# Scatters of a two-layer graph network: rows added to a zeroed table in place of plain writes

## The chip, the cores and the metric

One core of one Trainium2 chip. The metric is the device time of one execution in microseconds (us). A run before and a run after are told from each other by the median of several executions.

## What is computed

Two layers of a relational graph convolution with batch norm stand on a residual path. `x` has 50000 nodes of 128 features, there are 50000 edges with 128 features each and one of 8 types, and the edges come sorted by their destination `dst`. Cut to what matters:

```python
h = jnp.maximum(_layernorm(x, axis=-1), 0.0)
for l in range(2):
    m = jax.nn.relu(h[src] + xe)
    seg = etype * n + dst
    sums = jax.ops.segment_sum(m, seg, num_segments=R * n)
    cnt = jax.ops.segment_sum(jnp.ones((m.shape[0],), m.dtype), seg, num_segments=R * n)
    mean = sums / jnp.maximum(cnt, 1.0)[:, None]
    out = jnp.einsum('rnd,rdo->no', mean.reshape(R, n, -1), w)
    h = _batch_norm(out + h @ rt + b)      # relu after the first layer
x = x + h
```

Per layer, then: the row of each edge's source is gathered, the edge's features are added, the message is multiplied with the weight of the edge's type, and the products of all edges of one destination are summed into that node's row.

## The kernel before

**Tiles.** The 50000 edges are cut into NT = 394 tiles of 127 edges (a tile's partition 0 carries the running sum from the tile before). Up to four tiles that lie NG = 99 tiles apart make a group, so that each layer has 99 groups and four streams of edges side by side. In each layer one group after the other goes through this line of work:

- GpSimd (POOL) gathers 128 rows for each tile by an indirect DMA into the ring `hb` (`gather`, L684 to L690). Layer 0 reads `x`, layer 1 reads `h1_rows`.
- VectorE (DVE) and ScalarE (ACT) normalise or scale and shift them, and add the edge rows that SyncE (SP) has loaded.
- TensorE (PE) turns them (`turn`, L1366), DVE makes seven masked copies by edge type (L1000), and PE multiplies them by the eight weights (L1396, L1397). PE then sums the rows of equal destination by a 128x128 matrix (`node_sums`, L1401 to L1408).
- ACT copies the sums from PSUM to the ring `ob` of four groups (`sums_out`, L1201 to L1208). Before it writes a place, it waits until the scatters of four groups earlier have landed (`scat_out`).
- POOL writes each tile's 128 rows by one indirect DMA to the table `acc[l]` in HBM (`scatter`, L692 to L701, issued at L700).

**What lies in the table.** The rows of a node are summed within a tile and carried on to the next, and each node's row is written by one tile only: every other place of the tile gets a row number behind the nodes (`spare_row`, from `SPARE_ROW` = L61 on), so that all 128 indices of one scatter differ. Nodes without edges must read as zero. ACT fills the node rows of `acc[0]` with zeros at the start (L1147), SP those of `acc[1]` during layer 0 (L596), and POOL waits for these fills before a layer's first scatter (`acc_zero` in `layers`, L732 to L748). The spare rows are not filled and never read.

**The order on POOL.** One queue of instructions, written out by `layers`: first the gathers of the leading groups (20 in layer 0, 9 in layer 1), then for each tile in turn the gathers that are due (`gathers_before`, L713) and that tile's scatter. So gathers and scatters alternate until the last gather. From there 28 scatters, those of the last seven groups, are left. The scatter with `t == g` waits for `ob_ready`, the copy by ACT, and the third tile of each group waits for `tr_ps`, which keeps scatters behind the turn of a later group.

**The end of a layer.** `join_streams` (L718 to L726) waits for all scatters. It then adds the three rows that lie on the seams of the four streams, by one indirect DMA of three rows with `compute_op=ALU.add` and `bounds_check` (L725). The stage on nodes follows (`own_product`, `add_own`, `features`): it reads `acc[l]` in 49 chunks of 512 KB, for which SP waits on `joined` (L639).

**Two branches.** If `dst` is not sorted, `flag_i` is 1, and POOL counts keys and scatters one tile at a time with `scatter_alone` (L703), with add and bounds. The inputs here are sorted, and the `Else` branch (L764, L765) runs.

Of the kernel before, what the change touches and what calls it, by code (L numbers as in the profile page):

```python
# [11 lines left out]
ALU = mybir.AluOpType  # L12
# [29 lines left out]
def gnn_kernel(nc, x, src, dst, edge_attr, edge_type, weight, root, bias, gamma, beta, out):  # L42
    N, D = x.shape
# [78 lines left out]
    with ctx:  # L122
# [391 lines left out]
        def chunk_uses(c):  # L514
            return c // SLOTS + 1
# [151 lines left out]
        def _(pool):  # L667
# [13 lines left out]
            def at(ap):  # L681
                return bass.IndirectOffsetOnAxis(ap=ap, axis=0)

            def gather(g, t, l):  # L684
                gg = l * NG + g
                if t == g:
                    if g >= RING[l]:
                        pool.wait_ge(tr_ps, gg - RING[l] + 1)
                pool.indirect_dma_start(out=hb[:, hb_slot(gg), t // NG, :], out_offset=None, in_=(x, h1_tab)[l],  # L689
                                        in_offset=at(src_t[:, t:t + 1])).then_inc(got[hb_slot(gg)], 16)  # L690

            def scatter(g, t, l, add):  # L692
                gg = l * NG + g
                if t == g:
                    pool.wait_ge(ob_ready, gg + 1)

                if t // NG == 2 and g + 4 < NG:
                    pool.wait_ge(tr_ps, gg + 5)
                how = {"compute_op": ALU.add, "bounds_check": N - 1, "oob_is_err": False} if add else {}
                pool.indirect_dma_start(out=acc[l], out_offset=at(idx_t[:, t:t + 1]), in_=ob[:, gg % OB, t // NG, :],  # L700
                                        in_offset=None, **how).then_inc(scat_out[gg % OB], 16)  # L701

            def scatter_alone(g, t, l):  # L703

                gg = l * NG + g
                j = t // NG
                if j > 0:
                    pool.wait_ge(scat_out[gg % OB], 16 * (tiles_done(gg, OB) - len(tiles(g)) + j))
                elif gg > 0:
                    pool.wait_ge(scat_out[(gg - 1) % OB], 16 * tiles_done(gg - 1, OB))  # L710
                scatter(g, t, l, True)

            def gathers_before(n, l):  # L713

                first, least = LEAD[l] * H, LAST_LEAD * H
                return min(NT, first + n * (NT - first) // (NT - least))

            def join_streams(l):  # L718

                for s in range(OB):  # L720
                    last = max(k for k in range((l + 1) * NG) if k % OB == s)
                    pool.wait_ge(scat_out[s], 16 * tiles_done(last, OB))
                pool.wait_ge(join_at_ready, 1)
                pool.wait_ge(join_ready, l + 1)
                pool.indirect_dma_start(out=acc[l], out_offset=at(join_at[:, 0:1]), in_=join_sum[:, :], in_offset=None,  # L725
                                        bounds_check=N - 1, oob_is_err=False, compute_op=ALU.add).then_inc(joined, 16)  # L726
# [5 lines left out]
            def layers(put):  # L732
                for l in range(L):
                    if l == 0:
                        pool.wait_ge(acc_zero[0], 16 * ZN)
                        pool.wait_ge(idx_ready, 1)
                    else:
                        for s in range(SLOTS):
                            last = max(k for k in range(NC) if k % SLOTS == s)
                            pool.wait_ge(h1_out[s], 16 * chunk_uses(last))  # L740
                        for g, t in ORDER[:gathers_before(0, l)]:
                            gather(g, t, l)
                        pool.wait_ge(acc_zero[1], 16 * ZN)
                    for n, (g, t) in enumerate(ORDER):
                        for k in range(gathers_before(max(n - 1, 0), l), gathers_before(n, l)):
                            gather(*ORDER[k], l)
                        put(g, t, l)
                    join_streams(l)  # L748
# [13 lines left out]
                                            in_offset=at(key_i[:, j:j + 1])).then_inc(cnt_got, 16)  # L762
                layers(scatter_alone)
            with pool.Else():  # L764
                layers(lambda g, t, l: scatter(g, t, l, False))  # L765

        @block.vector
        def _(dve):
# [769 lines left out]
```

## Time and profile before

| | us |
|---|---|
| median of three executions | 2681.57 |
| lowest, highest | 2678.26, 2690.38 |
| the profiled execution's own time | 2674.33 |
| its span, first to last instruction | 2672.5 |
| PE busy | 2274.7 (85%) |
| DVE busy | 1964.9 (74%) |
| POOL busy | 1588.8 (59%) |
| ACT busy | 1012.7 (38%) |

The profile's rows come from one execution, 7.2 us under the median and 1.8 us longer than its span. Busy shares are means over stages that have different limits. The span has four stretches: layer 0's edges (to about 1060 us), layer 0's nodes (to about 1303 us), layer 1's edges (to about 2340 us), then layer 1's nodes and the output.

In the rows, `L700` is a line of the kernel, `<-` after an idle time names what ended it, and "issue" is time in which the engine waited for nothing that the profile shows. `arena` is the SBUF memory that holds `hb`, `ob` and most other rings, and `acc` stands for both tables.

### The profile page before, as it was taken

What the parts mean: (1) busy time and instruction counts of PE and PEld (TensorE: products, weight loads), DVE (VectorE), ACT (ScalarE), POOL (GpSimd) and SP (SyncE); (2) the same over time, 40 slices, a digit from 0 to 9 for tenths busy, and PEclk for the clock granted to TensorE, in tenths of its full rate; (3) what the DMA queues carried; (4) which work ended last, traced back from release to release, by engine and by line L of the source; (5) the groups of instructions that cost most, each with busy time, mean ns of one, the idle gap of its engine ahead of it and who ended that gap; (6) DMA issues with size and microseconds to landing.
All of it is one profiled execution on the core that took longest, in us unless ns stands there. A gap on an engine that the chain in (4) does not pass through costs nothing. (4 is left out here: it accounts for less than half of the span.)

```text
span 2672.5 us, 51180 instructions
## 1 busy us (share of the span) xinstructions
PE 2274.7 (85%) x19360; PEld 2188.4 (82%) x19360; DVE 1964.9 (74%) x5168; ACT 1012.7 (38%) x2117; POOL 1588.8 (59%) x1590
## 2 busy tenths in 40 slices
PE   2499999999988888787799998898889888889655
PEld 1499999999988888777699988888888888879644
DVE  8699998888877775787787676776667667477543
ACT  0355554444444443555222222222222222256544
POOL 7777777777777775000377777777777777700000
PEclk7699999999999898999899999999999999999855
DMA  8844444444433333898532222222222222178799
GB/s 338 293 157 146 147 152 134 138 139 135 140 128 119 123 116 114 304 307 304 180 90 87 76 86 83 84 87 74 83 85 76 75 76 89 67 266 308 274 323 313
DMA packets 232917, 422.03 MB, mean 158 GB/s; under 512 B 38083, under 2 KB 143134, under 8 KB 232668
## 3 DMA queue, kind: packets, MB, share of 16 engines
q1 hardware_dynamic: 160086, 233.75, 26.6%
q0 software_dynamic: 50496, 103.39, 12.5%
q10 hardware_dynamic: 22086, 81.56, 7.7%
q8 instruction: 157, 2.57, 0.4%
q14 instruction: 92, 0.75, 0.1%
HBM read 248.07 MB, written 170.49 MB: 157 GB/s over the span
## 5 line engine op out<-in xcount | busy, mean ns | idle before, releaser
L1396 PE MATMUL ps_y<-arena 128*128 128x128 f32 x11032 | 1392.4, 279 | 60.4 <-DVE arena L1000 56.6
L1396 PEld LDWEIGHTS ps_y<-arena 128*128 128x128 f32 x11032 | 1318.7, 195 | 74.2 <-DVE arena L1000 73.8
L700 POOL DMA_INDIRECT acc<-arena x788 | 781.8, 992 | 256.1 <-issue 235.4
L1000 DVE SCALAR_TENSOR_TENSOR arena<-ps_s,arena 128x512 f32<-128x512 f32 (+1 forms) x1386 | 842.9, 681 | 18.8 <-issue 15.1
L689 POOL DMA_INDIRECT arena<-h_rows,arena x394 | 400.1, 1016 | 362.9 <-DMA h_rows<-chunk_mem 243.2
L689 POOL DMA_INDIRECT arena<-in_x_dram,arena x394 | 402.0, 1020 | 126.5 <-issue 118.3
L1397 PE MATMUL ps_y<-arena 128*128 128x128 f32 x1576 | 307.5, 277 | 0.0
L1186 ACT ACTIVATE arena<-ps_y 128x512 f32<-128x512 f32 (+1 forms) x198 | 116.9, 591 | 462.8 <-PE ps_y L1397 462.8
L1178 ACT ACTIVATE arena<-ps_t 128x512 f32<-128x512 f32 (+1 forms) x198 | 116.2, 587 | 389.1 <-PE ps_t L1371 383.9
L1207 ACT ACTIVATE arena<-ps_o 128x512 f32<-128x512 f32 (+1 forms) x198 | 117.8, 595 | 380.6 <-DMA acc<-arena 345.4
L987 DVE TENSOR_TENSOR arena<-arena,bn_b 128x512 f32<-128x512 f32 (+1 forms) x99 | 69.9, 706 | 258.4 <-DMA arena<-h_rows,arena 258.3
L1397 PEld LDWEIGHTS ps_y<-arena 128*128 128x128 f32 x1576 | 242.0, 194 | 0.0
L1473 PE MATMUL ps_o<-root_sb,ht 128*128 128x128 f32 x1424 | 184.7, 285 | 46.3 <-ACT ht L1250 32.9
L1012 DVE TENSOR_SCALAR arena<-arena 128x128 f32<-128x128 f32 x788 | 220.5, 354 | 0.6 <-PE ps_o L1408 0.5
L1473 PEld LDWEIGHTS ps_o<-root_sb,ht 128*128 128x128 f32 x1424 | 171.9, 198 | 58.3 <-ACT ht L1250 44.5
L1408 PE MATMUL ps_o<-arena 128*128 128x128 f32 x1576 | 209.3, 276 | 9.9 <-issue 9.7
L1371 PE MATMUL ps_t<-ident,arena 128*128 128x128 f32 x788 | 125.8, 283 | 94.7 <-DVE arena L990 89.0
L1408 PEld LDWEIGHTS ps_o<-arena 128*128 128x128 f32 x1576 | 191.8, 192 | 11.8 <-issue 11.5
L1083 DVE TENSOR_TENSOR chunk_mem<-chunk_mem,ps_o 128x512 f32<-128x512 f32 x178 | 120.9, 686 | 95.7 <-PE ps_o L1473 43.7
L1371 PEld LDWEIGHTS ps_t<-ident,arena 128*128 128x128 f32 x788 | 84.0, 142 | 108.4 <-DVE arena L990 102.0
L1170 ACT ACTIVATE arena<-arena,nmr,rstd 128x128 f32<-128x128 f32 x394 | 160.9, 478 | 2.4 <-DVE nmr L973 2.3
L955 DVE BATCH_NORM_STATS2 st<-arena 128x6 f32<-128x128 f32 x394 | 85.4, 279 | 55.5 <-DMA arena<-in_x_dram,arena 55.4
(184 smaller groups left out, 2026.7 us busy)
## 6 DMA issues: line engine op xcount, KB each, us to landing
chunk_mem<-acc SPq DMA_DIRECT2D x98, 512.0 KB, 4.5
arena<-in_edge_attr_dram SPq DMA_DIRECT2D x190, 256.0 KB
acc<-arena ACTq DMA_DIRECT2D x28, 896.0 KB, 22.3
acc<-arena SPq DMA_DIRECT2D x28, 896.0 KB
h_rows<-chunk_mem ACTq DMA_DIRECT2D x49, 512.0 KB, 6.5
chunk_mem<-in_x_dram SPq DMA_DIRECT2D x41, 512.0 KB, 6.7
chunk_mem<-h_rows SPq DMA_DIRECT2D x40, 512.0 KB, 5.2
acc<-arena POOLq DMA_INDIRECT x788
```

The source lines that it names most:

```text
L689: pool.indirect_dma_start(out=hb[:, hb_slot(gg), t // NG, :], out_offset=None, in_=(x, h1_tab)[l], in_offset=at(src_t[:, t:t + 1])).then_i ...
L700: pool.indirect_dma_start(out=acc[l], out_offset=at(idx_t[:, t:t + 1]), in_=ob[:, gg % OB, t // NG, :], in_offset=None, **how).then_inc(sc ...
L1000: ins = v.scalar_tensor_tensor(mk[:, gg % MK, r, 0:n], ps_type[gg % 2][:, 0:n], float(r), mt[:, gg % MT, 0:n], ALU.is_equal, ALU.mult)
L1012: ins = v.tensor_scalar(sm[:, gg % SM, c], iota_f[:, :], ikey_t[:, t:t + 1], inv_t[:, t:t + 1], ALU.is_equal, ALU.mult)
L1083: v.tensor_tensor(rows, rows, ps_o[q][:, :], ALU.add).then_inc(sum_ready, 1)
L1170: ins = a_.activation(row, row, ACT.Relu, scale=rstd[:, g % 2, j:j + 1], bias=nmr[:, g % 2, j:j + 1])
L1207: a_.activation(ob[:, gg % OB, 0:w, :].rearrange("p w d -> p (w d)"), ps_o[gg % 2][:, 0:w * D], ACT.Copy).then_inc(ob_ready, 1)
L1371: last = te.transpose(ps_turn[:, j * D:(j + 1) * D], hb[:, hb_slot(gg), j, :], ident[:, :])
L1396: te.matmul(ps_y[gg % 2][:, c], mk[:, gg % MK, r, c], w_sb[l][:, r * D:(r + 1) * D], start=r == 0, stop=False)
L1397: last = te.matmul(ps_y[gg % 2][:, c], mt[:, gg % MT, c], w_sb[l][:, (R - 1) * D:R * D], start=False, stop=True)
L1408: te.matmul(ps_o[gg % 2][:, c], sm[:, gg % SM, c], yb[:, gg % 2, j, :], start=True, stop=True).then_inc(o_ps, 1)
L1473: last = te.matmul(ps_o[q][:, j * D:(j + 1) * D], ht[:, u % 2, k:k + D], root_sb[:, l * D:(l + 1) * D], start=True, stop=True)
```

## The change

`scatter` always passes `compute_op=ALU.add`: the DMA adds the tile's 128 rows to the rows of the table, which are zero for every node row, in place of writing over them. The bound (`bounds_check`, `oob_is_err`) is passed only when `scatter_alone` calls it. The `Else` branch passes `scatter` itself.

```diff
-            def scatter(g, t, l, add):
+            def scatter(g, t, l, alone=False):
                 gg = l * NG + g
                 if t == g:
                     pool.wait_ge(ob_ready, gg + 1)

                 if t // NG == 2 and g + 4 < NG:
                     pool.wait_ge(tr_ps, gg + 5)
-                how = {"compute_op": ALU.add, "bounds_check": N - 1, "oob_is_err": False} if add else {}
+                how = {"compute_op": ALU.add}
+                if alone:
+                    how.update(bounds_check=N - 1, oob_is_err=False)
                 pool.indirect_dma_start(out=acc[l], out_offset=at(idx_t[:, t:t + 1]), in_=ob[:, gg % OB, t // NG, :],
                                         in_offset=None, **how).then_inc(scat_out[gg % OB], 16)
...
             with pool.Else():
-                layers(lambda g, t, l: scatter(g, t, l, False))
+                layers(scatter)
```

`scatter_alone` still calls `scatter(g, t, l, True)`. Every engine keeps its instructions, their order and their waits. Each of the 788 scatters on POOL differs in that one operand, and its DMA now reads the 128 rows of the table too.

## Rows read from the trace of the kernel before

**Rows 1.** Busy time by stretch: window, its length, busy per engine (instructions), PEclk, DMA share, GB/s.

```profile
140.00:1008.00 868.00, 814.57 (x7223) 806.67 (x7222) 724.33 (x2437) 413.77 (x992) 663.90 (x671) 0.97 0.41 135
1060.00:1303.00 243.00, 191.54 (x1549) 174.08 (x1548) 185.27 (x632) 130.48 (x311) 0.50 (x1) 0.99 0.86 297
1303.00:2299.00 996.00, 893.04 (x7885) 869.83 (x7886) 712.32 (x1364) 234.78 (x419) 764.44 (x759) 0.99 0.28 83
2500.00:2600.00 100.00, 54.20 (x254) 42.85 (x253) 45.23 (x72) 46.32 (x65) 0.00 (x0) 0.61 0.84 294
```

**Rows 2.** What POOL waited for from 140 to 1008 us: total us, times, longest.

```profile
POOL acc L700 <- issue: 109.6, 360, 0.3
POOL arena L689 <- issue: 93.0, 305, 0.3
POOL arena L689 <- PE ps_t L1371: 1.5, 5, 0.3
POOL acc L700 <- PE ps_t L1371: 0.3, 1, 0.3
```

**Rows 3.** Instruction groups of POOL: count | busy us, mean ns | idle before.

```profile
L700 POOL DMA_INDIRECT acc<-arena x788 | 781.8, 992 | 256.1 <-issue 235.4 <-ACT arena L1207 17.1 <-PE ps_t L1371 3.3
L689 POOL DMA_INDIRECT arena<-in_x_dram,arena x394 | 402.0, 1020 | 126.5 <-issue 118.3 <-DVE arena L792 6.8 <-PE ps_t L1371 1.5
L689 POOL DMA_INDIRECT arena<-h_rows,arena x394 | 400.1, 1016 | 362.9 <-DMA h_rows<-chunk_mem 243.2 <-issue 119.2 <-ACT arena L1207 0.3
```

**Rows 4.** Timeline of POOL in the middle of layer 1: start us, us, instruction, idle before.

```profile
1800.38 0.97 POOL L700 DMA_INDIRECT acc<-arena  x1 [0.30 <-issue]
1801.66 0.98 POOL L689 DMA_INDIRECT arena<-h_rows,arena  x1 [0.30 <-issue]
1802.95 0.97 POOL L700 DMA_INDIRECT acc<-arena  x1 [0.30 <-issue]
```

**Rows 5.** Durations of L700: min/median/max ns, first and last start us.

```profile
L700 POOL DMA_INDIRECT acc<-arena x788: 965/972/1465, 128.7 to 2335.3; - x197
```

**Rows 6.** The line of the join: its instructions and its DMA's time to landing.

```profile
L725 POOLq MOVE  x2: 29/34/38, 1058.2 to 2337.6; - x2
L725 POOL DMA_INDIRECT acc<-join_sum,join_at x2: 1377/1378/1380, 1059.1 to 2338.4; - x2
...
DMA to landing us min/median/max: 2.5/2.5/2.5
```

**Rows 7.** Timeline of POOL at layer 0's end.

```profile
1008.73 0.98 POOL L689 DMA_INDIRECT arena<-in_x_dram,arena  x1 [0.30 <-issue]
1010.02 0.97 POOL L700 DMA_INDIRECT acc<-arena  x1 [0.30 <-issue]
...
1055.83 0.96 POOL L700 DMA_INDIRECT acc<-arena  x1 [0.30 <-issue]
```

**Rows 8.** What POOL waited for from 1000 to 1062 us.

```profile
POOL acc L700 <- ACT arena L1207: 11.2, 5, 3.2
...
POOL acc L700 <- PE ps_t L1371: 2.7, 3, 1.2
```

**Rows 9.** Timeline of POOL at layer 1's end.

```profile
2299.45 0.98 POOL L689 DMA_INDIRECT arena<-h_rows,arena  x1 [0.30 <-issue]
2300.73 0.97 POOL L700 DMA_INDIRECT acc<-arena  x1 [0.30 <-issue]
...
2335.25 0.97 POOL L700 DMA_INDIRECT acc<-arena  x1 [0.30 <-issue]
2338.43 1.38 POOL L725 DMA_INDIRECT acc<-join_sum,join_at  x1 [2.21 <-issue]
```

**Rows 10.** DMA queue of POOL: packets, MB, share of 16 engines.

```profile
q0 software_dynamic: 50496, 103.39, 12.5%
```

**Rows 11.** ACT's wait ahead of its copy into `ob`, whole span.

```profile
ACT arena L1207 <- DMA acc<-arena: 345.4, 83, 8.4
```

## The prediction

> **What bounds the kernel now.** I began with the busy time by stretch [rows 1]. In the two edge stretches PE is busy for 815 of 868 us and 893 of 996 us, so PE looks like the bound. POOL is busy only 664 and 764 us there, with no gap that stands out. The view that decides is what POOL waited for [rows 2]. From 140 to 1008 us POOL waited for another engine for 1.8 us in all, six times. The rest of its idle time is "issue", 0.30 us between one instruction and the next. The timeline in layer 1 shows it as a rhythm [rows 4]: scatter 0.97, gap 0.30, gather 0.98, gap 0.30, scatter again after 2.57 us. A quarter of POOL's time is thus this gap, and an engine that is 76% busy (664 of 868 us) has nothing left. **POOL's queue of indirect DMAs bounds both edge stretches**, with PE some 10% behind it. ACT shows the same from its side [rows 11]: it stood idle for 345 us before its copies into `ob`, until earlier scatters had landed. It is ready before POOL is.
>
> At the ends it differs. After layer 0's last gather 28 scatters are left [rows 7], and there POOL waited 11.2 us for ACT and 2.7 us for PE [rows 8]: PE sets that pace. Layer 1's last 28 scatters ran without a break, from 2300.73 to 2335.25 us, and then came the join [rows 9], on which the node stage hangs.
>
> So one number matters: how much longer POOL's instruction of a scatter takes when it carries the add. A nanosecond more on each is paid some 760 times.
>
> **The change, part by part.**
>
> *POOL's instruction.* Nothing is removed or moved. 788 scatters carry `compute_op=ALU.add`. The plain one takes 972 ns in the median [rows 5]. The mean of 992 holds some longer ones [rows 3], which I leave alone. Only the join's DMA carries an add before the change, and it takes POOL 1378 ns, both times, although it has 3 rows and not 128 [rows 6]. It differs from a plain scatter in three things: the add, the bound, and the 3 rows. The surcharge of 0.406 us belongs to one of them or is shared, and the trace can't say how.
>
> - Lower end: the add costs POOL nothing, 0 us. A gain has a reason against it: no instruction, wait, index or byte goes away.
> - Upper end: the whole surcharge is the add's, 0.406 us. Beyond that, POOL may have to set up a third address for each row (source, table for reading, table for writing) in place of two. If all of the plain 972 ns went into two addresses for each row, the third would cost 972/2 = 486 ns. Together 0.892 us.
> - I take 0.406 us. It is the price of the only row with the add, and it lies near the middle of the two ends (0.446).
>
> *How many of them are on the path.* Layer 0 has 394 - 28 = 366 scatters up to its last gather, all in the gapless rhythm: 366 x 0.406 = 148.6 us. The 28 at its end gain 28 x 0.406 = 11.4 us, which the 13.9 us of waits for ACT and PE there can take in [rows 7, 8]. If that cover were gone, it would be 11 us more. In layer 1 all 394 count, as its end has no waits [rows 9]: 394 x 0.406 = 160.0 us.
>
> *The DMA itself.* It reads 128 rows of the table more for each scatter. All of POOL's DMAs, 2 x 788 and two joins, took the 16 engines 12.5% of 2672.5 us [rows 10], that is 334/1578 = 0.21 us of each engine for one DMA of 8 rows an engine. Twice or three times that adds 0.2 to 0.4 us for a pair of gather and scatter. In layer 1 the engines are busy for 28% of 2.57 us, in layer 0 for 41% [rows 1]: 0.72 and 1.05 us. With 0.4 us more they are at 1.1 and 1.5 us of a pair that then takes 2.97 us. They don't fill up: 0 us. A later landing is hidden by the four groups of `ob`. ACT waits longer, and that wait costs nothing while POOL is the bound. At the end of each layer the last scatter's landing is on the path, but a tenth of a microsecond there is nothing.
>
> *PE, DVE and the clock.* Their work stays. In layer 1, PE's 893 us would then lie in 996 + 149 = 1145 us, 78% busy. The stretch from 1060 to 1303 us has PE at 79% with a granted clock of 0.99, nearly always the upper level of 2.4 GHz [rows 1]. So I take no loss of clock: 0 us. The node stages and the output keep their length, as they hang on the join and not on POOL.
>
> **The sum.** 148.6 + 160.0 = 308.6 us, on the profiled execution's own 2674.3 us: **2983 us**. That execution lies 7 us under the median of the runs shown. I leave that difference out, as it is 0.3%. What a measurement here can tell from no change is about 0.5%, 13 us.
>
> **The rivals.**
>
> *The add costs POOL nothing (not slower).* Then the 0.406 us belongs to the bound or to the shape of 3 rows. For it: the changed scatter has the plain one's shape, index list and queue, and carries no bound, so the plain row is closer to it in all but one operand. Also, an instruction of 3 rows that takes longer than one of 128 shows that rows are not what POOL's time mostly goes into. Against it: the same row says that something in the join is dear, and the add is one of three suspects. The point from which it decides is 17 ns for one scatter (13 us over 760). The time is 2674 us, between 2661 and 2695 with the spread of the runs.
>
> *A third address for each row on top.* Rows cost too, and the sum is up to 0.892 us: 760 x 0.892 = 678 us, and the 28 scatters at layer 0's end outgrow their cover by 25.0 - 13.9 = 11 us. That gives 3363 us. For it: the DMA must read the table from somewhere, and POOL's instructions are what tells it where. Against it: the 3-row join is already longer than 128 rows, so the share of rows in the 972 ns can't be most of it. In this case PE is busy for 893 of 1322 us, 68%, between the rows at 79% with clock 0.99 and at 54% with clock 0.61 [rows 1]. At 0.61 it would need 893 x 0.99/0.61 = 1449 us and would become the bound itself, 127 us more in each layer. The Trainium skill bears on this case in two places. "DMA: Bandwidth & Descriptors", section "SWDGE vs HWDGE vs iDMA", says that a GpSimd core computes for each DMA element a pair of descriptors, one read and one write. "Collectives: The Full Stack", section "The bandwidth ceiling: the fold count and why AG ≠ RS ≠ AR", says that an add in the DMA needs two source reads, each with its own read descriptor. By both, an estimate is three descriptors where there were two; without the join's surcharge that alone would give up to 760 x 0.486 = 369 us, 3044 us. No row here has shown such a descriptor yet.
>
> *The transfer becomes the bound.* If a row's read, add and write must end before the next row on that DMA engine starts, a scatter of 8 rows an engine takes long. The join bounds it: 2.5 us to landing less 1.38 us on POOL leaves 1.12 us for 3 rows [rows 6], so 0.37 to 1.12 us a row, by whether the three went one after another or side by side. Eight rows take 3.0 to 9.0 us, and the other 0.5 us of the pair (0.72 - 0.21) comes on top. Against 2.57 us now this adds 0.9 to 6.9 us for each of 788, 3.4 to 8.1 ms in all. It decides once a row takes over (2.97 - 0.51)/8 = 0.31 us. Against it: a plain scatter, all 8 rows an engine, lands within 1.4 us of its end on POOL (the last one ends at 2336.22, and POOL goes on with the join's first instruction at 2337.6 us [rows 6, 9]), so most of the join's 1.12 us is the way there and back. The Trainium skill, "DMA: Bandwidth & Descriptors", section "Two DMAs through the same engine are not ordered", reports that of two read-modify-write packets on one queue the second mostly read before the first had written. By that, rows overlap, and this rival is small.
>
> *The change does nothing.* It would, if the other branch ran. The 788 instructions on L700 are two layers of 394 tiles, in gapless order and without the one-by-one waits of `scatter_alone`, so `Else` runs [rows 3, 4].
>
> **How the numbers follow.** Forecast, 0.017 to 0.65 us for one scatter (2687 to 3168 us): 0.47. Nothing: 0.28. Third address, 0.65 us and more (3168 to some 3600 us): 0.14. Transfer bound: 0.07. Faster than the plain one, with no mechanism that I can price: 0.04. The range reaches from 2664 us, the lower edge of the case of no cost, to 3250 us, 0.76 us for one scatter, which keeps about a third of the third case. Left out are 0.04 below, 0.09 of the third case and 0.07: 0.20. Faster by over 0.5%: 0.04. Within 0.5%: 0.28. Slower: 0.68.
>
> **What would show it.** Right: L700's successor on POOL takes about 1.38 us for 128 rows, the gap stays at 0.30 us, POOL still waits for nobody between 140 us and the last gather, the two edge stretches grow by 150 and 160 us and the node stretches by nothing, and queue q0's share rises without POOL noticing. Wrong: POOL's instruction stays at 0.97 us (the add is free there). Or it takes far over 1.4 us. Or POOL begins to wait, for `ob_ready` or inside its own instruction for a full queue, while the gathers on the same queue land late and DVE waits for them (the transfer is the bound). Or PE's granted clock falls in layer 1 and PE, not POOL, ends last.

## The result and the profile after

The changed kernel takes **3141.88 us** (median of 8, 3138.1 to 3149.59) against 2681.87 us (median of 8): a ratio of 1.171, 95% interval 1.170 to 1.173. The forecast was slower, 2983 us within 2664 to 3250 us. The profiled execution took 3138.54 us, with a span of 3136.7 us, 464.2 us more than the span before.

First, the instruction groups of POOL after the change (count | busy us, mean ns | idle before, and what ended it), to be held against [rows 3]:

```profile
L702 POOL DMA_INDIRECT acc<-arena x788 | 1249.1, 1585 | 248.6 <-issue 238.9 <-ACT arena L1209 9.0 <-PE ps_t L1373 0.3
L689 POOL DMA_INDIRECT arena<-in_x_dram,arena x394 | 407.8, 1035 | 126.5 <-issue 118.6 <-DVE arena L794 6.8 <-PE ps_t L1373 1.2
L689 POOL DMA_INDIRECT arena<-h_rows,arena x394 | 400.6, 1017 | 363.1 <-DMA h_rows<-chunk_mem 243.4 <-issue 119.8
```

The scatter's mean rose from 992 to 1585 ns, and its busy time by 467.3 us. That is as much as the whole loss, and it stands on the first line already. Its durations (min/median/max) and a piece of the timeline in layer 1 show that it is not a few long ones:

```profile
L702 POOL DMA_INDIRECT acc<-arena x788: 1556/1574/2038, 129.8 to 2801.4; - x197
```

```profile
2098.96 1.57 POOL L702 DMA_INDIRECT acc<-arena  x1 [0.30 <-issue]
2100.84 1.01 POOL L689 DMA_INDIRECT arena<-h_rows,arena  x1 [0.30 <-issue]
2102.16 1.57 POOL L702 DMA_INDIRECT acc<-arena  x1 [0.30 <-issue]
```

The rhythm of [rows 4] is still there, with the same gap of 0.30 us. The scatter grew by 0.602 us in the median, the gather between two scatters by 0.03 us (0.98 to 1.01), and one round of both takes 3.20 us instead of 2.57. The gather's own code is unchanged: where layer 1 begins with gathers alone, their median is 944 ns before and 945 ns after. In alternation with scatters it is 982 ns before and 1014 ns after. Its mean over a layer rose less, by 15 and 1 ns, as fewer gathers are long: between layer 1's first scatter and last gather 3 take over 1.2 us, where 22 did before. What POOL waited for between 140 and 1285 us, by cause, shows that no wait came in its place:

```profile
POOL acc L702 <- issue: 117.9, 387, 0.3
POOL arena L689 <- issue: 93.9, 308, 0.3
POOL arena L689 <- PE ps_t L1373: 1.2, 4, 0.3
POOL acc L702 <- ACT arena L1209: 0.3, 1, 0.3
POOL acc L702 <- PE ps_t L1373: 0.3, 1, 0.3
```

POOL waited 1.8 us for others, as in [rows 2], though this window now takes in layer 0's end, where it had waited 13.9 us before [rows 8]. Others wait for POOL more: ACT, ahead of its copies into `ob`, 791.8 us where it was 345.4 [rows 11].

```profile
ACT arena L1209 <- DMA acc<-arena: 791.8, 114, 11.7
```

Where the 464.2 us lie can be read from six of POOL's instructions: layer 0's first scatter and last gather, the two joins, layer 1's first and last gather. Here they are from the timeline after, with layer 1's last scatter:

```profile
129.77 1.65 POOL L702 DMA_INDIRECT acc<-arena  x1 [8.74 <-ACT arena L1209]
...
1233.65 1.32 POOL L689 DMA_INDIRECT arena<-in_x_dram,arena  x1 [0.30 <-issue]
...
1289.84 1.36 POOL L727 DMA_INDIRECT acc<-join_sum,join_at  x1 [2.75 <-issue]
...
1534.56 1.04 POOL L689 DMA_INDIRECT arena<-h_rows,arena  x1 [243.36 <-DMA h_rows<-chunk_mem]
...
2749.32 1.01 POOL L689 DMA_INDIRECT arena<-h_rows,arena  x1 [0.30 <-issue]
...
2801.36 1.57 POOL L702 DMA_INDIRECT acc<-arena  x1 [0.30 <-issue]
2805.69 1.36 POOL L727 DMA_INDIRECT acc<-join_sum,join_at  x1 [2.75 <-issue]
```

The starts before are 128.7 us [rows 5], 1008.73 [rows 7], 1059.1 [rows 6], then 2299.45 and 2338.43 [rows 9]. Layer 1's first gather before was this one:

```profile
1303.68 1.02 POOL L689 DMA_INDIRECT arena<-h_rows,arena  x1 [243.18 <-DMA h_rows<-chunk_mem]
```

| stretch | before | after | more |
|---|---|---|---|
| to layer 0's first scatter | 128.7 | 129.8 | 1.1 |
| to layer 0's last gather | 880.0 | 1103.9 | 223.9 |
| to the join | 50.4 | 56.2 | 5.8 |
| layer 0's nodes | 244.6 | 244.7 | 0.2 |
| layer 1, to the last gather | 995.8 | 1214.8 | 219.0 |
| to the join | 39.0 | 56.4 | 17.4 |
| layer 1's nodes and the output | 334.1 | 331.0 | -3.1 |

All of it is in the two edge stretches. Up to the last gather each has 366 scatters, and 366 x 0.602 = 220 us is what each grew by, within 4 us.

The DMA side moved too. The row of POOL's DMA queue, to be read beside [rows 10]:

```profile
q0 software_dynamic: 138752, 103.39, 23.6%
```

88256 packets came on top, 112 for each scatter. Before, the 50496 packets are 32 for each of the queue's 1578 DMAs. 112 is 128 - 16, so I read it as 128 rows in 16 packets of 8 rows before, and one packet for each row now. The queue's time rose from 12.5% of 2672.5 us to 23.6% of 3136.7 us, that is by 406 us on each of 16 engines, 0.52 us for one scatter. The MB column is unchanged, so it doesn't hold the reading of the table. The windows of the edge stretches (window, length, busy per engine, PEclk, DMA share, GB/s) show that this filled nothing up:

```profile
140.00:1234.00 1094.00, 885.16 (x7263) 871.33 (x7262) 729.70 (x2445) 407.82 (x995) 888.85 (x674) 0.90 0.50 108
1534.00:2749.00 1215.00, 983.64 (x7918) 960.79 (x7917) 715.13 (x1369) 232.67 (x421) 983.40 (x759) 0.90 0.38 68
```

The DMA engines are at 50% and 38%, where they were at 41% and 28% [rows 1]. The fifth busy number is POOL's: 889 of 1094 us and 983 of 1215 us, the rest its 0.30 us gaps.

### The profile page after: what moved, and what is told of

It reads as the page before. It is cut to its first block and busy times, and to the rows that moved or that the text cites. A ratio compares the mean times of both kernels' runs of the same rounds, so it can differ in the third digit from the quotient of the medians.

```text
span 3136.7 us, 51180 instructions
## 1 busy us (share of the span) xinstructions
PE 2433.3 (78%) x19360; PEld 2340.0 (75%) x19360; DVE 1965.9 (63%) x5168; ACT 1002.6 (32%) x2117; POOL 2062.3 (66%) x1590
## 3 DMA queue, kind: packets, MB, share of 16 engines
q0 software_dynamic: 138752, 103.39, 23.6%
q8 instruction: 157, 2.57, 0.3%
## 5 line engine op out<-in xcount | busy, mean ns | idle before, releaser
L1398 PE MATMUL ps_y<-arena 128*128 128x128 f32 x11032 | 1491.6, 291 | 87.8 <-DVE arena L1002 85.8
L1398 PEld LDWEIGHTS ps_y<-arena 128*128 128x128 f32 x11032 | 1425.1, 208 | 96.6 <-DVE arena L1002 96.3
L702 POOL DMA_INDIRECT acc<-arena x788 | 1249.1, 1585 | 248.6 <-issue 238.9
L689 POOL DMA_INDIRECT arena<-h_rows,arena x394 | 400.6, 1017 | 363.1 <-DMA h_rows<-chunk_mem 243.4
L689 POOL DMA_INDIRECT arena<-in_x_dram,arena x394 | 407.8, 1035 | 126.5 <-issue 118.6
L1209 ACT ACTIVATE arena<-ps_o 128x512 f32<-128x512 f32 (+1 forms) x198 | 117.8, 595 | 815.8 <-DMA acc<-arena 791.8
L1410 PE MATMUL ps_o<-arena 128*128 128x128 f32 x1576 | 232.8, 295 | 153.1 <-issue 152.9
L1410 PEld LDWEIGHTS ps_o<-arena 128*128 128x128 f32 x1576 | 208.4, 206 | 163.9 <-issue 163.9
L1399 PE MATMUL ps_y<-arena 128*128 128x128 f32 x1576 | 317.4, 285 | 0.0
L1373 PE MATMUL ps_t<-ident,arena 128*128 128x128 f32 x788 | 137.1, 301 | 209.6 <-DVE arena L992 203.8
L1373 PEld LDWEIGHTS ps_t<-ident,arena 128*128 128x128 f32 x788 | 90.9, 151 | 225.2 <-DVE arena L992 218.7
L1399 PEld LDWEIGHTS ps_y<-arena 128*128 128x128 f32 x1576 | 253.1, 202 | 0.0
L974 DVE RECIPROCAL rstd<-sd 128x4 f32<-128x4 f32 (+1 forms) x99 | 18.6, 187 | 236.6 <-ACT sd L1159 236.5
```

Source lines behind the costliest of these rows:

```text
L1209: a_.activation(ob[:, gg % OB, 0:w, :].rearrange("p w d -> p (w d)"), ps_o[gg % 2][:, 0:w * D], ACT.Copy).then_inc(ob_ready, 1)
L1373: last = te.transpose(ps_turn[:, j * D:(j + 1) * D], hb[:, hb_slot(gg), j, :], ident[:, :])
L1398: te.matmul(ps_y[gg % 2][:, c], mk[:, gg % MK, r, c], w_sb[l][:, r * D:(r + 1) * D], start=r == 0, stop=False)
L1399: last = te.matmul(ps_y[gg % 2][:, c], mt[:, gg % MT, c], w_sb[l][:, (R - 1) * D:R * D], start=False, stop=True)
L1410: te.matmul(ps_o[gg % 2][:, c], sm[:, gg % SM, c], yb[:, gg % 2, j, :], start=True, stop=True).then_inc(o_ps, 1)
```

## The experiments

The change alone shows that the add is dear, and not what of it. Two theories stood against each other: a fixed sum for each instruction (setup), or a sum for each row (a third address). The bound and the shape of 3 rows were further suspects for the join's 1.378 us, and load on the DMA engines was one for part of the loss. In the cuts below, the lines for the branch that doesn't run are left out.

**The bound alone.** Scatters write plainly, with a bound as large as the table, so that no row is dropped:

```diff
-                how = {"compute_op": ALU.add}
+                how = {"bounds_check": P * F + NTP * P - 1, "oob_is_err": False}
```

> Scatters write plainly as before the change, but carry a bound (the size of the whole table, so that no row is dropped). The join of 3 rows with add and bound took POOL 1.36 to 1.38 us. Theory 'the add is dear': the bound costs POOL under 0.05 us, a scatter stays at 0.97 to 1.02 us, and the time is 2682 to 2720 us. Rival 'the bound is dear': a scatter takes 1.2 to 1.6 us, and at 760 scatters on the path the time is 2860 to 3160 us.

2715.56 us against 2684.97 us, ratio 1.012, interval 1.010 to 1.015. POOL's line in this run, with the move of the bound into a register ahead of each scatter:

```profile
L702 POOLq MOVE  x788: 29/29/38, 128.3 to 2362.5; - x197
L702 POOL DMA_INDIRECT acc<-arena x788: 980/1004/1525, 129.1 to 2370.5; - x197
```

A bounded plain scatter takes 1004 ns, 32 ns more than without a bound. At 760 on the path that is 24 us of the 31 us; gathers of layer 1 took 9 us more in all (mean 1039 for 1016 ns). So the bound is not what makes the join dear.

**Add and bound together.**

```diff
-                how = {"compute_op": ALU.add}
+                how = {"compute_op": ALU.add, "bounds_check": P * F + NTP * P - 1, "oob_is_err": False}
```

> Scatters add as after the change and carry a bound of the table's size too. Theory 'the add is dear and the bound nearly free': 1.57 to 1.65 us for a scatter, 3142 to 3200 us. Rival 'the bound is dear': its cost comes on top of 1.57 us, 1.8 to 2.2 us for a scatter, 3320 to 3620 us. If a bounded instruction goes through another code than an unbounded one, the two costs needn't add.

3142.31 us, ratio 1.171, interval 1.168 to 1.174: no different from the change itself. So is the line:

```profile
L702 POOL DMA_INDIRECT acc<-arena x788: 1554/1574/2090, 129.7 to 2800.6; - x197
```

The median is 1574 ns with and without the bound. On an adding scatter the bound's 32 ns are gone. The prices of the two don't add; why is not shown.

**The add in layer 0 only.**

```diff
-                how = {"compute_op": ALU.add}
+                how = {"compute_op": ALU.add} if l == 0 or alone else {}
```

> The add in layer 0's scatters alone, layer 1's write plainly. Theory 'POOL's queue bounds both edge stretches and the price is paid there': 366 scatters x 0.60 us = 220 us and some 5 us at the end of the stretch, 2682 + 225 = 2907 us, layer 1's edge stretch as before (997 us and 41 us at its end). Rival 'part of the cost is load on the DMA engines or the table that outlasts the instruction': layer 1's edge stretch or a node stretch changes by over 10 us.

2904.69 us against 2684.97 us, ratio 1.082, interval 1.079 to 1.085: 220 us more, where 225 us were worked out. The same marks on POOL's timeline as above:

```profile
1289.61 1.36 POOL L727 DMA_INDIRECT acc<-join_sum,join_at  x1 [2.73 <-issue]
...
1533.45 1.04 POOL L689 DMA_INDIRECT arena<-h_rows,arena  x1 [242.49 <-DMA h_rows<-chunk_mem]
...
2529.66 0.98 POOL L689 DMA_INDIRECT arena<-h_rows,arena  x1 [0.30 <-issue]
...
2568.28 1.40 POOL L727 DMA_INDIRECT acc<-join_sum,join_at  x1 [2.21 <-issue]
```

From layer 0's join to layer 1's first gather are 243.8 us (244.6 before), layer 1's gathers take 996.2 us (995.8), its end 38.6 us (39.0). Nothing of the loss outlasts the stretch in which the adding instructions run. The price is paid on POOL, where and as often as it is issued.

**Fewer rows in each scatter.** Three kernels scatter only the first n of each tile's 128 rows, plainly in layer 0 and adding in layer 1. The other rows are left out.

```diff
-                how = {"compute_op": ALU.add}
+                how = {"compute_op": ALU.add} if l == 1 or alone else {}
...
-                pool.indirect_dma_start(out=acc[l], out_offset=at(idx_t[:, t:t + 1]), in_=ob[:, gg % OB, t // NG, :],
+                n = 64
+                pool.indirect_dma_start(out=acc[l], out_offset=at(idx_t[0:n, t:t + 1]), in_=ob[0:n, gg % OB, t // NG, :],
```

For n = 64:

> Only the first 64 of each tile's 128 rows are scattered, the other 64 are left out; layer 0 writes plainly, layer 1 adds. The durations on POOL are what counts. Theory 'rows': the add costs POOL a sum per row, so layer 1's scatter takes 0.30 us longer than layer 0's (half of 0.60). Rival 'setup': the add costs a fixed sum for each instruction, as the 3-row join suggests, so the difference stays near 0.60 us.

For n = 3:

> Only the first 3 of each tile's 128 rows are scattered, the other 125 are left out; layer 0 writes plainly, layer 1 adds, no bound. At 64 rows a plain scatter took 0.90 and an adding one 1.43 us, at 128 rows 0.97 and 1.57 us. Theory 'a fixed part and a small part per row': lines through these points give 0.83 us plain and 1.30 us adding at 3 rows, 0.47 us between them, and the join's 1.36 us is this 1.30 us with some 0.03 us for the bound. Rival 'a shape of 3 rows is dear by itself': the plain 3-row scatter takes 1.1 us or more, and the add's fixed part is then under 0.3 us.

For n = 16:

> Only the first 16 of each tile's 128 rows are scattered, the other 112 are left out; layer 0 writes plainly, layer 1 adds, no bound. Theory 'a fixed part and a small part per row': 0.85 us plain, 1.32 us adding. Rival 'steps': the duration doesn't lie on the lines through 64 and 128 rows, by over 0.05 us.

The layers themselves make no difference: before the change the median is 972 ns in both, and after it 1574 ns in both. The scatters' durations (min/median/max ns), first layer 0's, then those of layer 1 in a window from 1400 us on, for n = 64:

```profile
L703 POOL DMA_INDIRECT acc<-arena x394: 891/896/1400, 127.9 to 1022.2; - x197
...
L703 POOL DMA_INDIRECT acc<-arena x368: 1406/1433/1689, 1399.6 to 2491.7; - x184
```

for n = 16:

```profile
L703 POOL DMA_INDIRECT acc<-arena x394: 832/838/1323, 127.8 to 1014.6; - x197
...
L703 POOL DMA_INDIRECT acc<-arena x364: 1279/1318/1702, 1401.1 to 2448.8; - x182
```

and for n = 3:

```profile
L703 POOL DMA_INDIRECT acc<-arena x394: 847/862/1357, 129.2 to 1023.5; - x197
...
L703 POOL DMA_INDIRECT acc<-arena x367: 1331/1353/1748, 1401.5 to 2474.7; - x184
```

| rows | plain, ns | adding, ns | the add, ns |
|---|---|---|---|
| 3 | 862 | 1353 | 491 |
| 16 | 838 | 1318 | 480 |
| 64 | 896 | 1433 | 537 |
| 128 | 972 | 1574 | 602 |

From 16 to 128 rows a plain scatter gains (972 - 838)/112 = 1.2 ns a row and an adding one (1574 - 1318)/112 = 2.3 ns. The add is thus some 0.46 us for each instruction and 1.1 ns for each row, 0.14 us at 128 rows. Three quarters of the price is a fixed sum, and the theory of setup holds in the main, with a part per row beside it. What POOL does in the fixed part, no run shows. At 64 rows 0.30 us was the one expectation and near 0.60 us the other; 0.54 us was measured. The rivals for the last two runs fall: a plain scatter of 3 rows is not dear, 862 ns, and 16 rows lie within 0.02 us of the lines. At 3 rows the lines gave 0.83 and 1.30 us, so they miss by 0.03 and 0.05 us. Nor is the 0.03 us for the bound in the join borne out: in the run of 3 rows the join takes 1346 ns in the mean, no longer than the scatter of 3 rows without a bound.

One more suspect is that POOL waits inside its instruction for a queue that fills, as an adding scatter has more packets. The queue's rows for 64 and for 16 rows settle this for the fixed part:

```profile
q0 software_dynamic: 69408, 77.57, 14.4%
q0 software_dynamic: 50496, 58.20, 10.0%
```

At 64 rows 18912 packets came on top of 50496, 48 (64 - 16) for each of the 394 adding scatters. At 16 rows none came, and the add still costs 480 ns. So the fixed part goes neither with packets nor with a full queue. Above 16 rows, each row more is also a packet more, so whether the 1.1 ns belong to the row or to its packet is not shown.

The single times of these runs say the same in another way: 2832 us at 64 rows, 2787 us at 16, 2815 us at 3, next to one execution before at 2701 us beside the last two. With 3 of 128 rows left to write, and the add in layer 1 alone, the kernel is still slower than the one that writes all of them plainly.

## Why the prediction came out as it did

**POOL's queue bounds the edge stretches: right.** The gap stayed at 0.30 us, POOL waited for 1.8 us in its window, and the loss is the number of scatters times what each grew.

**How many are on the path: right.** 366 scatters in layer 0 and all 394 in layer 1. At layer 0's end the cover was smaller than the forecast had it. The 13.9 us of waits stand in eight gaps [rows 8], and each holds the 0.30 us that a gap lasts anyway, so 11.5 us could be covered. The forecast's 11.4 us would just have fitted. The 28 scatters there took 1.56 us each instead of 0.97, 16.5 us more in all: 5.0 us past the cover. The last gather took 0.3 us more (1.32 for 0.98), and the gap before the join 0.4 us more (2.75 for 2.33). Together that is 5.7 us, and the stretch grew by 5.8 us.

**The price of the add: mis-sized.** The forecast took 0.406 us, and 0.602 us was measured. The step that failed is the comparison of the join with the plain scatter. It set an add on 3 rows against a plain write of 128 and took the difference as a surcharge that the add could at most have whole. The rows of the plain instruction hid a part of it: 972 - 862 = 110 ns go with its other 125 rows. By the runs, the join's 406 ns are 491 ns for the add on 3 rows, less those 110 ns. The other 25 ns (1378 - 1353) can't be given to the bound, as the join took from 1346 to 1379 ns in the mean from run to run. So the "whole surcharge" was no upper end for the setup, and the part that the add has per row stood in a rival and not in the forecast. That 0.406 us lay near the middle of the two ends was no reason for it. The sum came to 309 us of 464, and the time lies inside the range because the range ran up to 0.76 us for a scatter and down to no change at all. Put right, the sum is 760 x 0.602 = 458 us, 5 us at layer 0's end, and 6 us because the gathers' mean rose too (407.8 - 402.0 and 400.6 - 400.1): 469 us, against 464 us measured (by the means, 1585 - 992 = 593 ns, the first term is 451 us).

**The rivals.** "Nothing" is excluded by 0.602 us against its limit of 0.017. "A third address for each row on top" was half true: there is a part per row, 140 ns and not up to 486. That rows are not most of POOL's time was right, some 0.15 of 0.97 us, but the reason given for it, the long join of 3 rows, did not show it: the join was long by its add. The Trainium skill's count ("Collectives: The Full Stack", section "The bandwidth ceiling: the fold count and why AG ≠ RS ≠ AR") of two source reads for an add goes the way that the measured row went, 2.3 ns instead of 1.2, but no run here shows a descriptor. The pair of descriptors is counted by the Trainium skill ("DMA: Bandwidth & Descriptors", section "SWDGE vs HWDGE vs iDMA") for each DMA operation; that a row is one was the prediction's reading. The estimate made from both, 3044 us by descriptors alone, missed, because most of a scatter's time on POOL, some 0.82 of 0.97 us, does not go with rows at all. "The transfer becomes the bound" did not occur: 50% and 38% of the DMA engines. The last adding scatter landed within 1.89 us of its end on POOL (2802.93 us to the join's first instruction), plain within 1.4 us. From 16 rows to 128, that is from one row on a DMA engine to eight if they are spread evenly, the time from the start of the last adding scatter to that of the join went from 3.50 us (1.28 and the gap of 2.22) to 4.32 us (1.57 and 2.75): 0.12 us for each row more on an engine. So the rows did not run one after another at 0.37 us or more each. This agrees with what the Trainium skill's "DMA: Bandwidth & Descriptors", section "Two DMAs through the same engine are not ordered", reports of overlapping read-modify-writes.

**Two terms that were set to nothing.** The DMA's own time grew by 0.52 us for a scatter, past the 0.2 to 0.4 us that were worked out. It cost next to nothing, as said: the gaps before the two joins, in which POOL waits for the last landing, grew from 2.33 and 2.21 to 2.75 us each. PE's granted clock was the other: the forecast took no loss, but it fell in layer 1 from 0.99 to 0.90, nearly always at 2.4 GHz before and for part of the time at 1.2 GHz after, and PE's busy time there went from 893 [rows 1] to 984 us. That step missed. The row that it was read from, PE 79% busy at 0.99 [rows 1], did not carry over: here PE is busy for 81% of the stretch at 0.90. The lower clock cost no time, because PE had 1215 us by then and POOL waited for it no longer than before.

## What to carry to other kernels

Where a queue of indirect DMAs has no gap left but the one between instructions, count its time per instruction, not per byte. Here a scatter of 3 rows cost POOL nearly what one of 128 did, and an add on it cost another 0.5 to 0.6 us, so where each row is written once and its tile has the final sum, write plainly. And when the price of an operand is taken from the only row that has it, bring both rows to the same shape first, or the part that goes with the shape hides inside the price.

## What the runs showed of the hardware that was not expected

- POOL's time for an indirect scatter of n rows of 512 bytes: 838 ns at 16 rows, 972 ns at 128; with an add, 1318 and 1574 ns. 3 rows took longer than 16, by 24 and 35 ns.
- A bound cost 32 ns on a plain scatter (1004 against 972 ns) and nothing that can be seen on an adding one (1574 against 1574 ns).
- An adding scatter has 144 packets of queue q0 where a plain one has 32, which fits one packet a row. It keeps each DMA engine busy for an estimated 0.73 us instead of 0.21 us, from the queue's rows, if a plain scatter takes what a gather does.
- A gather of 128 rows took POOL 944 ns in the median among gathers alone, 982 ns in alternation with plain scatters and 1014 ns with adding ones.
